# Perceiver block on one core: beginning, weight split and last expert reordered

**Profile.** The page is one execution under the profiler, slowest core; times in us unless marked ns, Lnnn a source line. Parts: engine busy times, 40 slices in busy tenths (PEclk is TensorE's granted clock), DMA queues, the critical chain, the costliest instruction groups (busy, mean ns, idle before and its releaser), DMA issues.

```text
span 284.1 us, 8258 instructions
## 1 busy us (share of the span) xinstructions
PE 257.2 (91%) x3555; PEld 194.1 (68%) x3555; DVE 123.4 (43%) x343; ACT 174.6 (61%) x248; POOL 41.0 (14%) x70
## 2 busy tenths in 40 slices
PE   7888999989999989999998499997898899979994
PEld 2455865765678668668675367776798558969994
DVE  5796255203722003783337402343776315673211
ACT  6467567896686985767988288775343453305550
POOL 5511002312000030010012730000101340000000
PEclk9999899999999999999999799999999999999999
DMA  7369984997089300009979000000000000000000
GB/s 210 83 107 206 253 185 145 164 203 196 2 157 206 87 2 2 2 3 188 209 230 411 12 2 2 2 2 2 0 1 2 1 2 2 0 18 2 0 2 18
DMA packets 4653, 23.63 MB, mean 83 GB/s; under 512 B 1315, under 2 KB 1924, under 8 KB 2500
## 3 DMA queue, kind: packets, MB, share of 16 engines
q1 hardware_dynamic: 4212, 22.83, 33.8%
q10 hardware_dynamic: 402, 0.23, 0.3%
HBM read 9.17 MB, written 0.26 MB: 33 GB/s over the span
## 4 chain that ended last, share of the span: by engine, by line
PE 69%; ACT 9%; DVE 9%; issue 6%; POOL 4%; DMA 1%; DVEq 0%; ACTq 0%; POOLq 0%
PE ps L1113 17%; PE ps L1099 13%; PE ps L1379 9%; ACT probs L533 8%; PE ps L1050 6%; PE ps L1043 5%; PE ps L1326 3%; POOL e_a L487 3%; PE ps L1357 2%; PE ps L1285 2%; PE ps L1358 2%; PE ps L1359 2%; PE ps L1333 1%; PE ps L1298 1%; DVE y L999 1%
## 5 line engine op out<-in xcount | busy, mean ns | idle before, releaser
L533 ACT ACTIVATE probs<-ps 128x1024 f32<-128x1024 f32 x128 | 122.9, 1025 | 41.8 <-PE ps L1099 41.8
L1113 PE MATMUL ps<-probs,vx 128*9 128x128 f32 x2048 | 69.5, 278 | 1.0 <-ACT probs L533 1.0
L1113 PEld LDWEIGHTS ps<-probs,vx 128*9 128x9 f32 x2048 | 50.8, 92 | 17.3 <-issue 7.0
L1099 PE MATMUL ps<-qx,kx 64*128 64x256 f32 x512 | 54.2, 318 | 6.9 <-ACT probs L533 6.9
L1099 PEld LDWEIGHTS ps<-qx,kx 64*128 64x128 f32 x512 | 36.5, 189 | 26.0 <-ACT probs L533 17.2
L1379 PE MATMUL ps<-w,hid 128*128 128x128 f32 x256 | 32.6, 277 | 2.3 <-DVE y L999 2.2
L588 ACT ACTIVATE hid<-ps 128x256 f32<-128x256 f32 x64 | 22.7, 384 | 18.9 <-PE ps L1359 18.9
L1379 PEld LDWEIGHTS ps<-w,hid 128*128 128x128 f32 x256 | 30.4, 192 | 4.0 <-issue 3.9
L1357 PE MATMUL ps<-tThi,w1hi 128*128 128x256 f32 x64 | 19.7, 307 | 1.0 <-ACT hid L588 0.4
L999 DVE SCALAR_TENSOR_TENSOR y<-ps,gates,y 128x128 f32<-128x128 f32 x32 | 9.7, 346 | 24.1 <-PE ps L1379 24.1
L694 DVE COPY vx<-ps 128x512 f32<-128x512 f32 x12 | 8.3, 692 | 26.2 <-PE ps L1050 26.2
(11 more groups left out here) (223 smaller groups left out, 272.6 us busy)
## 6 DMA issues: line engine op xcount, KB each, us to landing
kx<-khi SPq DMA_DIRECT2D x32, 256.0 KB, 5.2
kx<-klo SPq DMA_DIRECT2D x16, 256.0 KB, 5.2
w<-in_w SPq DMA_DIRECT2D x2, 2048.0 KB, 10.7
ctxT<-in_ctx SPq DMA_DIRECT2D x3, 768.0 KB, 8.1
kx<-kx SPq DMA_DIRECT2D x1, 1024.0 KB, 10.4
wa<-in_wa SPq DMA_DIRECT2D x1, 960.0 KB, 9.7
ctxT<-in_ctx SPq DMA_DIRECT2D x2, 384.0 KB, 5.4
xb<-in_x SPq DMA_DIRECT2D x1, 256.0 KB, 3.2
```

Of the source, the lines that this page charges most:

```text
L533: nc.scalar.activation(probs[:, m % NBUF_P, :].rearrange("p (a n) -> p a n", a=2), score_buf(m), ACT.Exp).then_inc(probs_ready, 1)
L1099: last = mm(ps[:, 2 * (m % 2) + half, bass.ts(n, PT)], kx[rows, par, g, k:k + P], qx[rows, par, g, 0:PT], start=True, stop=True)
L1113: last = mm(ps[32 * i:32 * i + VW, PO + par, bass.ts(g, T)], vx[:, par, 2 * t + n, GH * g + i, :], probs[:, m % NBUF_P, bass.ts(i // 2 * 4 ...
```

**Timings so far.**

| what | value |
|---|---|
| timed runs, median (lowest, highest) | 290.09 us (288.91, 291.67) |
| profiled execution, time / span | 286.1 us / 284.1 us |
| TensorE, ScalarE, VectorE, GpSimd busy | 257.2, 174.6, 123.4, 41.0 us |
| mean granted TensorE clock, whole span | 0.988 |
| granted clock from 26 to 45 us, TensorE busy there | 0.91, 18.45 of 19.00 us |
| last high part of K written by ScalarE (chunks at 9.45, 10.75, 11.61, 12.47, each 0.58) | 13.05 us |
| 32 value products, their share of the chain at most steps | 0.99 us |
| one mask on GpSimd after 165 us (two take 1.22 us) | 0.61 us |
| VectorE idle after 174 us, 183.4 us and 192 us | 4.30, 2.64, 3.61 us |

**Reference program.**

```python
q = layernorm(x) @ Wq + bq            # B=4, T=128, D=128, H=16, HD=8
k, v = ctx @ Wk + bk, ctx @ Wv + bv   # ctx: [4, 2048, 96]
x = x + softmax(q k^T * scale) v @ Wo + bo
...
h = layernorm(x)                      # after recurrence, causal attention and MLP
g = softmax(h @ Wr); top 2 of 8 experts, weights normalised
x = x + sum_e gate_e * (relu(h @ W1[e]) @ W2[e])   # W1: [8, 128, 512], W2: [8, 512, 128]
```

**Modification.** The beginning: K's low parts are written right behind the tokens' transpose, and VectorE's small constants ahead of it; the bias rows come by four DMAs in place of four products; the copies of the high parts are issued ahead of those of the low part; the fourth chunk of V is projected in the loop. The split of `w1` is cut into four pieces, spread over later stages. The last expert writes its two halves into two other banks, and each sequence is stored by itself. The diff, cut to its core (declarations of semaphores, the places of stages and waits that only follow from it are left out):

```diff
...
@@ -275,15 +273,18 @@
         MISC, PO = 6, 4
 
         POOL_GROUPS = 2
-        Q_ORDER = (G, 0, 1, 2, 3)
-        Q_BANKS, V_BANKS = (4, 5, 7, 0, 1), (2, 3, 7, 5)
+        Q_ORDER = (0, G, 1, 2, 3)
+        Q_BANKS, V_BANKS = (4, 5, 7, 0, 1), (MISC, 7, 5, 7)
+        V_LATE = {2: 3}
 
 
         STAGE_BANKS = ((6, 7, 4), (0, 1, 5))
         EARLY_BANK = (5, 0)
         HID_BANKS, OUT = (2, 3, 6, 7), 4
 
-        PREPARE = (1, 3, 5, 7, 9, 13, 15, 17, 19, NT - 3, NT - 2, NT - 1)
+        LAST = (NT - 3, NT - 2, NT - 1)
+        PREPARE = {1: (3, 5, 7, 9, 11, 13, 15, 17, 21, *LAST), 2: (1, 3, 5, 7, 9, 11, 13, 15, 19, *LAST),
+                   3: (1, 3, 5, 7, 9, 13, 15, 17, 19, *LAST)}
 
         TAIL_PE = [NT * 2 + m for m in (2, 5, 8, 14, 16, 22, 26, 28)] + [
             NT * 3 + m for m in (0, 2, 2, 4, 4, 6, 6, 8, 8, 10, 10, 13, 14, 16, 20, 22, 23, 24, 25, 26, 28)]
...
@@ -321,6 +322,9 @@
                 next(streams[n][0], None)
             for stages, _, _ in streams:
                 assert next(stages, "end") == "end"
+
+        def expert_bank(e, b):
+            return HID_BANKS[3 - b] if e == E - 1 else OUT
 
         def score_buf(m):
             return ps[:, 2 * (m % 2):2 * (m % 2) + 2, :]
@@ -351,14 +355,18 @@
             for par in range(2):
                 sp.dma_start(ctxT[DC:DC + 1, par, :], ctx_d[par, DC:DC + 1]).then_inc(ctx_ones, 16)
             sp.dma_start(ctxT[0:DC, 1, :], ctx_d[1, 0:DC]).then_inc(in_ctx[1], 16)
+            for p in range(PITCH):
+                sp.dma_start(bq_rows[p:P:PITCH, :], vec_d[0:GD, 8:8 + G]).then_inc(in_bq, 16)
 
             def copy_k(b, par):
 
-                sp.wait_ge(k_lo, CH * b + CH)
+                sp.wait_ge(k_hi, CH * b + CH)
                 for g in range(G):
                     if b == 0:
                         sp.wait_ge(k_ones_set[g], 1)
-                    for p, part in enumerate((khi, klo, khi)):
+                    for p, part in ((0, khi), (2, khi), (1, klo)):
+                        if g == 0 and p == 1:
+                            sp.wait_ge(k_lo, CH * b + CH)
                         sp.dma_start(kx[p:P:PITCH, par, g, :].bitcast(F32),
                                      part[GD * g:GD * g + GD, :].bitcast(F32)).then_inc(k_rep[g], 16)
 
@@ -383,9 +391,10 @@
             sp.dma_start(w1[:, :, :], w1_d).then_inc(in_w1, 16)
             sp.dma_start(w2[:, :, :, :], w2_d).then_inc(in_w2, 16)
             for a in range(2):
-                sp.wait_ge(expert_used[a], E)
-                sp.dma_start(out_d[:, HB * a:HB * a + HB, :], y1[:, HB * a:HB * a + HB, :]).then_inc(stored, 16)
-            sp.wait_ge(stored, 32)
+                for b in range(HB):
+                    sp.wait_ge(expert_used[a], E + b)
+                    sp.dma_start(out_d[:, HB * a + b, :], y1[:, HB * a + b, :]).then_inc(stored, 16)
+            sp.wait_ge(stored, B * 16)
 
 
         @block.gpsimd
@@ -407,20 +416,17 @@
             pool.affine_select(out=ident[:, :], in_=ident[:, :], compare_op=ALU.not_equal, fill=1.0, base=0,
                                pattern=[[-1, P]], channel_multiplier=1).then_inc(consts_ready, 1)
             link(pool.memset(neg_half[:, :, :], -0.5))
-            pool.wait_ge(consts_ready, 1)
-            spread(ident_rows, ident[:, :]).then_inc(ident_spread, 1)
-            link(pool.memset(kx[:, 0, 3, 0:S // 2].bitcast(F32), 1.0))
+            pool.memset(kx[:, 0, 3, :].bitcast(F32), 1.0).then_inc(k_ones_set[3], 1)
             pool.wait_ge(pow_asked, 1)
             pool.tensor_tensor(rstd[:, 0, :], rstd2[:, 0, :], neg_half[:, 0, :], ALU.pow).then_inc(pow_done, 1)
 
-            pool.memset(kx[:, 0, 3, S // 2:S].bitcast(F32), 1.0).then_inc(k_ones_set[3], 1)
             link(pool.memset(headsel[:, :], 1.0))
             link(pool.affine_select(out=headsel[:, :], in_=headsel[:, :], compare_op=ALU.is_ge, fill=0.0, base=0,
                                     pattern=[[-HD, H]], channel_multiplier=1))
             pool.affine_select(out=headsel[:, :], in_=headsel[:, :], compare_op=ALU.is_ge, fill=0.0, base=HD - 1,
                                pattern=[[HD, H]], channel_multiplier=-1).then_inc(consts_ready, 1)
 
-            pool.wait_ge(in_w, IN_W)
+            pool.wait_ge(in_w, 16)
             spread(wq_rows, wx[:, WX["wq"]:WX["wq"] + D]).then_inc(wq_spread, 1)
             pool.memset(vx[:, :, :, :, HD:VW].rearrange("p a k h o -> p (a k) (h o)"), 1.0).then_inc(vones_ready, 1)
 
...
@@ -522,10 +528,14 @@
                 else:
                     nc.scalar.activation(qs[:, :], bank(Q_BANKS[n]), ACT.Identity, bias=col("bq")).then_inc(q_biased, 1)
             act.wait_ge(vones_ready, 1)
-            for c in range(CH):
+
+            def save_first_v(c):
                 act.wait_ge(v_proj, c + 1)
                 nc.scalar.copy(vx[:, 0, CH * c:CH * c + CH, :, 0:HD],
                                bank(V_BANKS[c]).rearrange("p (k h d) -> p k h d", k=CH, h=H)).then_inc(v_ready, 1)
+
+            for c in range(CH - 1):
+                save_first_v(c)
 
             def exp_step(b, m):
                 act.wait_ge(probs_used, NT * b + m + 1)
...
@@ -594,6 +604,8 @@
             for b in range(B):
                 for m in range(NT):
                     exp_step(b, m)
+                    if b == 0 and m in V_LATE:
+                        save_first_v(V_LATE[m])
                     for n in TAIL_ACT:
                         if n == NT * b + m:
                             next(first)
@@ -639,15 +651,7 @@
             dve.wait_ge(in_x, 16)
             moments(xb)
             dve.tensor_scalar(rstd2[:, 0, :], mv[:, :, 1], LN_EPS, None, ALU.add).then_inc(pow_asked, 1)
-            dve.wait_ge(pow_done, 1)
-            for b in range(B):
-                dve.tensor_scalar(t1[:, b, :], xb[:, b, :], mv[:, b, 0:1], rstd[:, 0, b:b + 1], ALU.subtract,
-                                  ALU.mult).then_inc(norm_ready, 1)
-            dve.wait_ge(normT_ready, 1)
-            dve.tensor_copy(tT[:, :], bank(MISC)).then_inc(tT_ready, 1)
-            dve.memset(ps[:, PO:PO + 2, :], 0.0).then_inc(po_cleared, 1)
-            dve.wait_ge(consts_ready, 2)
-            link(dve.tensor_reduce(headsel4[:, :], headsel[:, :].rearrange("p (g i) -> p i g", g=G), AX.X, ALU.max))
+            dve.wait_ge(consts_ready, 1)
             link(dve.tensor_reduce(one_rows[:, :], ident[:, ONE:P:PITCH], AX.X, ALU.max))
             link(dve.tensor_reduce(low_rows[:, :], ident[:, 2:P:PITCH], AX.X, ALU.max))
             link(dve.tensor_scalar(low_rows[:, :], low_rows[:, :], -1.0, None, ALU.mult))
@@ -657,6 +661,12 @@
                     last = dve.tensor_scalar(headsel2[32 * n:32 * n + 32, i:i + 1], one_rows[32 * n:32 * n + 32, :],
                                              float(n % 2 == i), None, ALU.mult)
             link(last)
+            dve.wait_ge(pow_done, 1)
+            for b in range(B):
+                dve.tensor_scalar(t1[:, b, :], xb[:, b, :], mv[:, b, 0:1], rstd[:, 0, b:b + 1], ALU.subtract,
+                                  ALU.mult).then_inc(norm_ready, 1)
+            dve.wait_ge(normT_ready, 1)
+            dve.tensor_copy(tT[:, :], bank(MISC)).then_inc(tT_ready, 1)
 
             def save_k_low(b, c, src):
 
@@ -757,21 +767,28 @@
 
             for c in range(CH):
                 save_k_low(0, c, bank(c))
-            dve.wait_ge(bq_spread, 1)
-            dve.tensor_scalar(bq_rows[:, :], ps[:, MISC, 0:G], col("scale"), None, ALU.mult).then_inc(rows_scaled, 1)
-            for c in range(CH):
+                if c == 1:
+                    max_k(0)
+            dve.wait_ge(in_vec, 16)
+            dve.wait_ge(in_bq, PITCH * 16)
+            dve.tensor_scalar(bq_rows[:, :], bq_rows[:, :], col("scale"), None, ALU.mult).then_inc(rows_scaled, 1)
+            for c in range(1, CH):
                 max_k(c)
+            split_q(0)
             dve.wait_ge(q_biased, Q_ORDER.index(G) + 1)
             link(dve.tensor_reduce(qabs[:, :], qs[:, :].rearrange("p (b t) -> p b t", b=B), AX.X, ALU.max,
                                    apply_absolute_value=True))
             ask_bound(0, 0)
-            for g in range(G):
+            judge_bound(0, 0)
+            dve.wait_ge(q_split, 1)
+            q_group(dve, 0, 0, 0)
+            for g in range(1, G):
                 split_q(g)
                 if g < POOL_GROUPS:
                     dve.wait_ge(q_split, g + 1)
                     q_group(dve, 0, 0, g)
-                if g == 0:
-                    judge_bound(0, 0)
+            dve.wait_ge(consts_ready, 2)
+            link(dve.tensor_reduce(headsel4[:, :], headsel[:, :].rearrange("p (g i) -> p i g", g=G), AX.X, ALU.max))
             dve.tensor_scalar(half_b[:, :], vec[:, VEC["bg"]:VEC["bd"] + 1:2], 0.5, None,
                               ALU.mult).then_inc(half_ready, 1)
             shift(0, 0)
@@ -908,22 +925,27 @@
```

(104 more changed lines are left out.)

**Outcome.** The kernel now needs 3.3% less time.

The changed kernel took 280.45 us, median of six runs (277.38 to 282.46); the kernel before, timed beside it, 288.98 us, median of six (285.99 to 291.67). The ratio is 0.9672 with a 95% interval of 0.9582 to 0.9762, so the change takes about 9.5 us (6.9 to 12.1) off the 290.09 us from which I had started. The ratio leaves out the two slow runs of the changed kernel, one of which is the profiled one (282.38 us, span 280.9 us). That one ran at half clock early on, so I read the beginning from later profiles.

A forecast was written before the change was run, and what follows sets the result against it. TensorE was taken to bound the kernel nearly everywhere, busy 91% of the span. Savings of 4.9 + 1.8 + 1.1 = 7.8 us from 290.1 us gave 282.3 us; the forecast was 282.6 us, between 280 and 286.5 us.

The forecast's parts named there:

- 4.9 us in the middle: Splitting all experts' weights at once delays GpSimd's causal masks: 3.6 us of TensorE wait plus 1.3 us of slow products saved.
- 1.8 us at the beginning: Before the loop: first scores 2.5 to 3 us earlier, less about 1.1 us for the fourth V chunk in the loop.
- 1.1 us at the end: Last expert: other banks remove TensorE's 0.86 us wait; one addition and its store go beneath the second product.
- The way in which I could have been wrong: Loop start: holes ahead lower TensorE's clock, 18.45 us of work takes up to twice as long; slower by over 1%: 0.02.

**Why the prediction had the right causes and too small a sum.**

Forecast were 282.6 us and a range of 280 to 286.5 us, from three terms: 4.9 us in the middle, 1.8 us at the beginning, 1.1 us at the end. Measured were 9.5 us less by the ratio; the median of all six runs, 280.45 us, lies just inside the range, and that of the four fastest, 278.6 us, below it.

**The main cause is the split of the experts' weights, and its term was too small in two of the three profiles that have it whole.** VectorE subtracted all eight experts' weights in one instruction of 4.73 us. A mask of GpSimd that started beside it ended 0.5 us after it and took 4.81 us where 0.63 us is its own time, and TensorE stood still for 3.6 us. With the split alone cut into pieces of 1024 columns and spread, two masks took 1.22 us together everywhere. The step between the moments at which VectorE saves the third and the fourth sequence's cross attention went from 47.2 us to 42.8 us; with the same pieces one behind the other at the old place it was 43.0 us. So it is the length of the single instruction that costs, not where the work stands. In all eight profiles that step is 47.2 to 50.6 us with the whole split and 41.8 to 43.0 us without it. The Trainium skill, page "SBUF — State Buffer", section "Who interferes with whom", says that a VectorE instruction with two inputs in SBUF contends with a GpSimd instruction that reads SBUF, and that the later one blocks fully until the other is done. The subtraction has both inputs in SBUF, and the trace agrees (4.81 us against 0.63 us).

**The step that failed was to price the wait, and what follows it, by one profile.** I counted 3.6 us of wait and 1.3 us for slow products behind it, from a profiled execution of 286.1 us, and took the sum off a median of 290.1 us. For that one execution the 4.9 us were about right, even a little too much (47.2 to 42.8 us is 4.4 us). In two other profiles with the whole split (the last expert changed alone, the beginning changed alone) TensorE waited 4.1 and 4.3 us, the granted clock was 0.77, 0.50 and 0.71, or 0.75, 0.50 and 0.72, in the three windows of 5 us from 155 us on, and the step took 50.1 and 50.6 us. There the split is worth 7.2 to 7.7 us (down to 42.8 us), not 4.9 us. The wait is longer the earlier the masks start behind the beginning of the split, which begins when its load lands: 1.66 us after it with the 3.6 us, 1.20 and 0.96 us after it with the 4.1 and 4.3 us.

The 4 us between the profiled run and the median were the hint. Of 14 later runs of the kernel before with their clock on record, twelve had mean granted clocks of 0.964 to 0.981; only the two fastest (285.17 and 287.00 us, at 0.987) were like the profiled one (0.988). An estimate of the time at the lower clock is twice the missing share of the clock times the span: 6.8 us in the profiled run, 16 us on average in the 14, and 8 us in the six runs of the changed kernel (0.982 to 0.988). These 8 us less, at half clock, are worth at most 4 us of time. Where in the timed runs the clock was low is not shown, as only profiled runs have rows; so it is argued and not measured that the mask wait accounts for all of it.

**The beginning** was forecast to bring the first scores 2.5 to 3 us forward, to lose 1.1 us of that to the projection of the fourth chunk of V, which moved into the loop, and so to keep 1.8 us. The scores came about 2.1 us earlier where no slow stretch lay ahead of them (21.3 to 21.5 against 23.4 to 23.6 us). The chunk cost at most 0.3 us: from the first scores to the end of the first sequence it was 41.7 us at full clock, against 41.5 and 41.6 us with the old beginning. So 2.0 us were left (62.98 against 65.02 us). That this is near 1.8 us is luck, for two misses cancel: the gain was too large, and the price of the chunk too.

In three of four profiles with the new beginning the clock fell within 8 us behind the first scores (0.74 and 0.69, or 0.80 and 0.64, from 23 to 29 us; 0.50 from 29 to 32 us in the third), and the stretch up to the end of the first sequence was 1.2, 2.2 and 3.7 us longer than at full clock. The old beginning was hit too, in two of four profiles (0.71 and 0.72, and 0.93 and 0.50, from 26 to 32 us), so this is not shown to be caused by the change. By its timed runs alone (290.4 us, beside 285.2 to 291.9 us) the new beginning is not decided.

**The way in which I could have been wrong**, a slow clock that doubles up to 18 us of work where the loop starts, appeared only in part: 1.2 to 3.7 us, and in the worst case 1.2 us of it are a stop of TensorE, 42 us into the run, for which the profile shows no cause.

**The end** was forecast at 1.1 us. With the last expert alone changed, its stretch from the output products to the last addition fell from 5.55 to 4.12 us, and at most 0.1 us of the 1.4 us went back into the stores: 1.3 us stay.

**Two terms were missing.** The change lets VectorE copy the last sequence's output ahead of a normalisation of 0.6 us. TensorE waits 0.9 us for it rather than 1.8 us, and the step to this copy is 42.1 and 41.8 us, against 42.6 us with that order put back. A gain of the order in timed runs is not shown: 0.9752 (0.9669 to 0.9836) without it, 0.9676 (0.9615 to 0.9738) with it. And with the new places of the next sequences' projections the step from the first to the second finished sequence is 38.7 or 38.8 us in all four profiles, against 39.1 us in the four with the old places.

At full clock in the beginning the terms add up to 7.2 + 2.0 + 0.6 + 0.4 + 1.3 = 11.5 us where the wait had its long slow stretch, and to 4.4 + 2.0 + 0.6 + 0.4 + 1.3 = 8.7 us where it was short. The measured 9.5 us lies between.

**What to carry to other kernels.**

When GpSimd stands on TensorE's path, look at the longest single VectorE instruction beside it. Here that was a subtraction with two operands in SBUF; a long cast held a mask up too, from 0.63 to as much as 1.83 us. Cutting both into pieces of about 1 us took TensorE's wait away without moving any work. Price a wait of several microseconds with the slow products behind it, and take both from more than one execution. Where the profiled run lies well away from the median of the timed runs, the rows describe another case than the time from which the sum is subtracted.

**What the runs showed of the hardware.**

In the profile of the changed kernel, TensorE's wait of 2.45 us for the context was followed by a granted clock of 0.52 from 8 to 14 us. A wait of 2.43 us at the same place, with the pieces at the old place and the old beginning, was followed by 0.51; waits of 2.27, 2.49 and 2.63 us there, in the second profile of the changed kernel, with the last expert and with the spread pieces alone, by 1.00. So the same gap may or may not cost the clock. The Trainium skill, page "TensorE: Matmul & The Clock Gate", section "HAM oscillation — how this bites in real kernels", describes a kernel whose matmuls start again at the lower clock after each wait for a load, so that the price is paid once for every wait. The three waits of 3.6, 4.1 and 4.3 us for a mask agree: each had a slow stretch that began during it or right behind it, and between 160 and 170 us TensorE did 134 products behind the wait of 4.1 us, but 176 behind the one of 3.6 us. The waits of 2.3 to 2.6 us for the context agree in two of five cases.

The first warm-up products, 13 of them and issued from 1.4 us on, ended between 5.7 and 7.2 us in the eight profiles. Between 3.1 and 4.8 us the kernel before ran 5 of them and the one with the spread pieces 7, though the granted clock of both reads 1.00 there, so the rows don't show why. Whenever they ended, the first projection of the context began between 8.1 and 8.6 us. An early end makes the wait for the context longer (1.3 to 2.6 us), not the kernel faster.
